# State-space front of a gated cross-attention block on eight cores: projection swept one context half at a time, softplus exponential and logarithm kept in PSUM tile by tile

## The chip, the cores and the metric

One Trainium2 chip, eight cores. Each core computes one half (256 positions) of one of four sequences. The metric is the device time in microseconds of the slowest of the eight cores.

## The reference

The block has four stages, each adding to `x` (4 x 512 x 512, float32). The change touches the first one alone, a state-space layer whose input is the context (4 x 512 x 256) and whose gate is the layer norm of `x`:

```python
x  = einsum('ed,bld->bel', in_proj_w, ctx)          # projection, 512 channels
u  = silu(conv4(x) + conv_b)                        # causal, depthwise, 4 taps
x_dbl = einsum('ke,bel->bkl', x_proj_w, u)          # 16 + 16 + 16 rows: dt, B, C
delta = softplus(einsum('er,brl->bel', dt_proj_w, dt_lo) + dt_proj_b)
A  = -exp(A_log)
# for each of 512 positions, 16 states for each channel:
state = state * exp(delta * A) + (delta * u) * B
y     = sum over states of state * C
y  = (y + D * u) * silu(layernorm(x))
x  = x + tanh(g) * y
```

After it come a gated feed-forward layer of width 1408, a cross-attention with 16 heads, and a mixture of eight experts with a router of twelve. All is float32; most products are made from high and low parts.

## The kernel before

The program is written by hand for five engine queues (SyncE issues the DMAs, TensorE multiplies, VectorE is DVE, ScalarE is ACT, GpSimd is POOL) with one semaphore for each kind of step. Nothing plans the order: each queue runs in the order in which it is written, and each step waits for the counts it names.

In the state-space stage the 512 channels are four tiles `t` of 128 partitions, with the 512 positions along the free dimension. Its parts in front of the state loop:

- **Projection** (L1346 to L1353): TensorE takes the tiles in the order 0, 1, 3, 2 (`PROJECTED`), and for each of them both halves `k` of the context dimension (`CK` = 2). ScalarE copies each bank to `xpad` (L640).
- **Convolution**: VectorE makes tiles 0, 1 and 2 with one `tensor_scalar` (L965) and three `scalar_tensor_tensor` (L970) each. TensorE makes tile 3 (`PE_CONV`) with diagonal taps (L1358). First the three columns before the core's own positions are scaled by `carry`; for tile 3 GpSimd does that (L505), after it has scaled the feed-forward weights of tile 0 (L492). ScalarE applies the silu (L645, L648); between these it rounds feed-forward weights (L634), for which it waits for a DMA and for L492.
- **x_proj and dt**: TensorE makes `x_dbl` (L1364), ScalarE copies it to `xdbl` (L663), SyncE sends its B rows to memory and fetches them back broadcast to all partitions (`Brow`, L427, four chunks of four rows). TensorE makes the four tiles of dt in banks 0 to 3 (L1369).
- **Gate norm**: VectorE normalises `xz` in four steps (L984). The profile calls this buffer `state`, as it lies where the states lie later.
- **Softplus** as relu(v) - lost + ln(1 + exp(-|v|)), where `lost` is (w - 1) - e for w = 1 + e, a correction for the digits lost in the sum. ScalarE writes |v| (L668, buffer `soft_e`) and e (L675, in place) for all tiles; VectorE the relu of tiles 0 and 1 (L996, `soft_r`), then for each tile w (L1000, `soft_w`) and `lost` (L990, over `soft_e`). ScalarE takes the logarithm (L682, in place) and the relu of tiles 2 and 3 (L684). GpSimd subtracts (L521). The sum `delta` is VectorE's for tiles 0 to 2 (L1012) and GpSimd's for tile 3 (L525). VectorE makes `du` = delta * u (L1007). In the profile `soft_e` and `soft_w` carry the name `drive`, `soft_r` carries `state`: all of them lie in SBUF.

The **state loop** follows: for each of 16 states `n`, ScalarE writes the decay exp(delta * A) of each tile to bank `t` (L713), GpSimd the drive du * B (L536, single tiles for n = 0, pairs of tiles after), and VectorE runs the scan over the positions (L1038), with one addition to `y` for each n (L1026; L1045 for the first). TensorE turns the states, ScalarE weighs them by C (L693). GpSimd's queue holds L521 and L525 in front of the first drive; a drive of n = 0 waits for its `du`. The feed-forward stage starts when the loop is done, and the weights after its first three tiles are requested then.

```python
for t in range(ET):
    magnitude(t + 1) ... ACT.Exp, scale=-1.0        # ScalarE: Abs and Exp of all tiles
for t in range(ET):                                 # ScalarE: Ln of all, Relu of two
for t in range(ET):
    nc.vector.tensor_scalar(soft_w[:, t, :], soft_e[:, t, :], 1.0, None, ALU.add)
    without_one(t)                                  # VectorE: all lost digits first
for t in range(ET - 1):                             # then delta(t) and du(t - 1)
```

Of the kernel before, what the change touches and what calls it, by code (L numbers as in the profile page):

```python
# [29 lines left out]
RELU_ACT = 2  # L30
# [121 lines left out]
def build(nc, small_in, x_own, x_gate, ctxT_in, in_wT, dtT, ffn_w, down_s, value_w, attn_w, expert_w, out):  # L152
# [122 lines left out]
     a_xdps, a_xdbl, a_dt, a_abs, a_relu, a_exp, a_one, a_lost, a_rl, a_ln, a_delta, a_du, a_xdTps, a_xdT, a_relu_act, a_Bout,  # L275
# [3 lines left out]
         "xdps", "xdbl", "dt", "abs", "relu", "exp", "one", "lost", "rl", "ln", "delta", "du", "xdTps", "xdT", "relu_act",  # L279
         "Bout", "decay", "drive", "scan", "turn", "tap", "y", "ysc", "ysum", "gated", "x"))  # L280
    a_delta_pool = sem("a_delta_pool")
# [62 lines left out]

    def delta_ready(eng, t):

        eng.wait_ge(*((a_delta, t + 1) if t < ET - 1 else (a_delta_pool, 1)))
# [49 lines left out]
    with nc.Block() as block:  # L397
# [70 lines left out]
        def _(pool):  # L468
# [13 lines left out]

            pool.wait_ge(ds_loaded, 16)
# [19 lines left out]
            before = xpad[:, PE_CONV, T:T + DC - 1]  # L503
            pool.wait_ge(a_xpad, PROJECTED.index(PE_CONV) + 1)
            nc.gpsimd.tensor_scalar(before, before, carry, 1.0, ALU.mult, ALU.mult).then_inc(a_cut_pool, 1)  # L505
# [12 lines left out]
            for t in range(ET):  # L518
                pool.wait_ge(a_lost, t + 1)
                pool.wait_ge(*((a_relu, t + 1) if t < RELU_ACT else (a_relu_act, t - RELU_ACT + 1)))  # L520
                nc.gpsimd.tensor_tensor(soft_r[:, t, :], soft_r[:, t, :], soft_e[:, t, :], ALU.subtract).then_inc(a_rl, 1)  # L521

            pool.wait_ge(a_rl, ET)
            pool.wait_ge(a_ln, ET)
# [96 lines left out]
        def _(act):  # L621
# [44 lines left out]
            def magnitude(t):  # L666
# [3 lines left out]
            magnitude(0)  # L670
            for t in range(ET):
                if t + 1 < ET:
                    magnitude(t + 1)
                act.wait_ge(a_abs, t + 1)
                nc.scalar.activation(soft_e[:, t, :], soft_e[:, t, :], ACT.Exp, scale=-1.0).then_inc(a_exp, 1)  # L675
# [3 lines left out]
            for t in range(ET):  # L679
                act.wait_ge(a_one, t + 1)  # L680
                act.wait_ge(a_lost, t + 1)
                nc.scalar.activation(soft_w[:, t, :], soft_w[:, t, :], ACT.Ln).then_inc(a_ln, 1)  # L682
                if t + RELU_ACT < ET:
                    nc.scalar.activation(soft_r[:, t + RELU_ACT, :], bank[t + RELU_ACT][:, :], ACT.Relu,  # L684
                                         bias=one("dtb", t + RELU_ACT)).then_inc(a_relu_act, 1)
# [21 lines left out]
            def decays(n, t):  # L707
# [3 lines left out]
                else:  # L711
                    delta_ready(act, t)
# [224 lines left out]
        def _(dve):  # L937
# [50 lines left out]
            def without_one(t):  # L988
                dve.wait_ge(a_one, t + 1)
                nc.vector.scalar_tensor_tensor(soft_e[:, t, :], soft_w[:, t, :], -1.0, soft_e[:, t, :],  # L990
                                               ALU.add, ALU.subtract).then_inc(a_lost, 1)

            for t in range(RELU_ACT):

                dve.wait_ge(a_abs, t + 1)
                nc.vector.tensor_scalar(soft_r[:, t, :], bank[t][:, :], one("dtb", t), 0.0, ALU.add, ALU.max  # L996
                                        ).then_inc(a_relu, 1)
            for t in range(ET):
                dve.wait_ge(a_exp, t + 1)
                nc.vector.tensor_scalar(soft_w[:, t, :], soft_e[:, t, :], 1.0, None, ALU.add).then_inc(a_one, 1)  # L1000
                without_one(t)
            dve.wait_ge(a_u, ET)
            dve.wait_ge(a_wiped, 1)

            def delta_u(t):
                delta_ready(dve, t)
                nc.vector.tensor_tensor(du[:, t, :], delta[:, t, :], u[:, t, :], ALU.mult).then_inc(a_du, 1)  # L1007

            for t in range(ET - 1):
                dve.wait_ge(a_ln, t + 1)  # L1010
                dve.wait_ge(a_rl, t + 1)
                nc.vector.tensor_tensor(delta[:, t, :], soft_w[:, t, :], soft_r[:, t, :], ALU.add).then_inc(a_delta, 1)  # L1012
                if t:
                    delta_u(t - 1)
            for t in (ET - 2, ET - 1):
# [329 lines left out]
        def _(pe):  # L1345

            for n, t in enumerate(PROJECTED):
                for k in range(CK):
                    if n == 0:
                        pe.wait_ge(a_ctx_loaded[k], 32)  # L1350
                    i = nc.tensor.matmul(bank[t][:, :], inw[:, k, t * P:(t + 1) * P], ctxT[:, k, :],
                                         start=(k == 0), stop=(k == CK - 1))
                i.then_inc(a_inproj, 1)  # L1353
# [380 lines left out]
```

## Time and profile before

| | us |
|---|---|
| median of 3 runs | 459.09 |
| lowest and highest of them | 455.97, 459.95 |
| time of the profiled execution | 461.14 |
| its span on the slowest core (core 1) | 459.3 |
| spans of all cores | 450.1 to 459.3 |

The profile is of the slowest core of one execution. Its span runs from the first to the last instruction; the execution's own time is 1.84 us longer than that. It is also 2.05 us above the median of the three runs, so differences are worked out within the profile and then set off from the median.

### The profile page before, as it was taken

Reading aid. Unit: us, or ns where it says so; the run is one execution under the profiler, and the core shown is the slowest. Engines: PE = TensorE matmul, PEld = TensorE weight load, DVE = VectorE, ACT = ScalarE, POOL = GpSimd, SP = SyncE. Lnnn points to the kernel's source line nnn. Section 1 sums busy time; section 2 is a strip of 40 time slices with the busy share of each in tenths; the row PEclk is TensorE's granted clock in tenths of the full one; section 3 lists DMA queues with packets and bytes.
Section 4 is the critical chain, followed back from the end, with each engine's and each line's share of the span. In section 5 each row is a group of like instructions: output and inputs, shape, how many; then the busy total and the mean of one; then the engine's idle time right before and its main releaser. Section 6 shows DMA issues by size and latency. Waiting matters only on the chain.

```text
span 459.3 us, 6264 instructions; the slowest of 8 cores (450.1 to 459.3 us)
## 1 busy us (share of the span) xinstructions
PE 384.9 (84%) x2236; PEld 317.0 (69%) x2236; DVE 339.2 (74%) x498; ACT 256.0 (56%) x398; POOL 281.5 (61%) x175
## 2 busy tenths in 40 slices
PE   5775687777777978989898988989898889499997
PEld 1323555545525967968798887989787679499995
DVE  1889999999986535777677878777787566955353
ACT  3446477777761535463767568666757547143510
POOL 1565899998913468955565766786772346445440
PEclk9897799999976998999899999989999989888888
DMA  8929300000005264421345123221310012333301
GB/s 207 324 103 300 95 0 1 1 0 1 0 1 194 79 176 147 137 70 30 120 151 202 51 69 94 69 68 49 120 65 0 2 30 109 138 137 137 139 1 46
DMA packets 9103, 42.08 MB, mean 92 GB/s; under 512 B 976, under 2 KB 1104, under 8 KB 7408
## 3 DMA queue, kind: packets, MB, share of 16 engines
q1 hardware_dynamic: 9072, 41.68, 28.1%
q8 instruction: 18, 0.29, 0.3%
q14 instruction: 13, 0.11, 0.1%
HBM read 41.12 MB, written 0.56 MB: 91 GB/s over the span
## 4 chain that ended last, share of the span: by engine, by line
DVE 35%; PE 35%; issue 12%; ACT 8%; POOL 5%; DMA 4%; SPq 1%; DVEq 0%; ACTq 0%; POOLq 0%
PE bank L356 13%; PE bank L1643 8%; DVE state L1038 8%; DMA f_raw<-ffn_w 4%; PE bank L1453 4%; DVE c_kms L1091 2%; DVE y L1026 2%; DVE c_max L1163 2%; DVE c_pT L1105 2%; DVE c_kss L1087 2%; POOL f_w L498 2%; PE bank L1502 2%; PE bank L1559 2%; DVE c_nmax L1168 2%; ACT f_w L634 2%
## 5 line engine op out<-in xcount | busy, mean ns | idle before, releaser
L536 POOL TENSOR_TENSOR drive<-du,Brow 128x1024 f32<-128x1024 f32 (+1 forms) x34 | 75.8, 2266 | 3.4 <-DVE state L1038 1.7
L1038 DVE TENSOR_TENSOR_SCAN state<-bank,drive 128x512 f32<-128x512 f32 x64 | 72.8, 1191 | 0.0
L582 POOL TENSOR_TENSOR e_w<-e_raw,e_w 128x2048 fp32r<-128x2048 f32 (+1 forms) x9 | 40.9, 4540 | 34.7 <-ACT e_w L849 34.7
L713 ACT ACTIVATE bank<-delta,aneg 128x512 f32<-128x512 f32 x64 | 44.1, 692 | 20.9 <-DVE state L1038 19.3
L1643 PE MATMUL bank<-e_xT,e_w 128*128 128x256 f32 x384 | 51.8, 299 | 0.0
L1643 PEld LDWEIGHTS bank<-e_xT,e_w 128*128 128x128 f32 x384 | 51.2, 211 | 0.7
L384 POOL TENSOR_TENSOR c_w<-c_raw,c_w 128x1024 fp32r<-128x1024 f32 (+1 forms) x24 | 48.6, 2027 | 0.0
L577 POOL TENSOR_SCALAR c_p<-c_p,c_rsum 128x512 f32<-128x512 f32 x32 | 22.7, 723 | 31.7 <-DVE c_rsum L1175 31.7
L1453 PE MATMUL bank<-f_xT,f_w 128*128 128x256 f32 x264 | 35.3, 293 | 6.2 <-POOL f_w L498 6.2
L1453 PEld LDWEIGHTS bank<-f_xT,f_w 128*128 128x128 f32 x264 | 33.7, 197 | 9.1 <-POOL f_w L498 8.2
L1423 PE MATMUL bank<-ident,state 128*128 128x128 f32 x128 | 24.3, 295 | 17.3 <-DVE state L1038 17.3
L1423 PEld LDWEIGHTS bank<-ident,state 128*128 128x128 f32 x128 | 14.7, 144 | 33.9 <-DVE state L1038 27.9
L498 POOL TENSOR_TENSOR f_w<-f_raw,f_w 128x512 fp32r<-128x512 f32 x11 | 21.9, 1995 | 25.6 <-ACT f_w L634 25.6
L830 ACT ACTIVATE c_p<-bank,c_nmax,c_rq 128x512 f32<-128x512 f32 x32 | 24.7, 777 | 19.9 <-DVE c_nmax L1168 19.9
L356 PE MATMUL bank<-e_w,e_hs 128*128 128x512 f32 x96 | 27.5, 446 | 6.3 <-DVE e_hs L1276 6.3
L849 ACT ACTIVATE e_w<-e_raw 128x3072 fp32r<-128x3072 f32 (+1 forms) x10 | 22.6, 2256 | 10.3 <-PE bank L356 9.2
L356 PEld LDWEIGHTS bank<-e_w,e_hs 128*128 128x128 f32 x96 | 20.9, 225 | 10.6 <-DVE e_hs L1276 6.5
L1394 PE MATMUL bank<-v_w_first,ctxT 128*128 128x256 f32 x96 | 24.8, 405 | 3.8 <-ACT c_vraw L704 3.8
L356 PE MATMUL bank<-c_pT,c_vhi 128*128 128x256 f32 x120 | 23.8, 297 | 2.0 <-DVE c_pT L1105 2.0
L356 PE MATMUL bank<-c_w,c_ctx 128*128 128x256 f32 x192 | 25.4, 282 | 0.0
L1528 PE MATMUL bank<-c_xT,c_w 128*128 128x256 f32 x192 | 25.2, 286 | 0.0
L356 PE MATMUL bank<-c_k,c_q 128*128 128x512 f32 x96 | 24.9, 394 | 0.2 <-DVE c_q L1105 0.2
(187 smaller groups left out, 914.4 us busy)
## 6 DMA issues: line engine op xcount, KB each, us to landing
e_raw<-expert_w SPq DMA_DIRECT2D x8, 1536.0 KB, 8.2
f_raw<-ffn_w SPq DMA_DIRECT2D x11, 768.0 KB, 5.1
c_raw<-attn_w SPq DMA_DIRECT2D x16, 512.0 KB, 3.9
Brow<-B_rows SPq DMA_DIRECT2D x4, 1024.0 KB, 10.3
c_raw<-attn_w SPq DMA_DIRECT2D x8, 256.0 KB, 3.2
v_w_first<-value_w SPq DMA_DIRECT2D x1, 1536.0 KB, 16.2
state<-x_gate SPq DMA_DIRECT2D x1, 1024.0 KB, 11.0
ctxT<-ctxT SPq DMA_DIRECT2D x2, 256.0 KB, 3.8
```

The costliest lines, as they stand in the source:

```text
L356: i = nc.tensor.matmul(o, a, m, start=(n == 0), stop=(n == len(steps) - 1))
L384: eng.tensor_tensor(c_w[:, p % 2, 1, at:to], c_raw[:, at:to], c_w[:, p % 2, 0, at:to].bitcast(F32), ALU.subtract).then_inc(c_wlo[w], 1)
L498: nc.gpsimd.tensor_tensor(f_w[:, t % F_SPLIT, 1, 0], f_raw[:, t % F_RAW, 0], f_w[:, t % F_SPLIT, 0, 0].bitcast(F32), ALU.subtract).then_in ...
L536: nc.gpsimd.tensor_tensor(drive[:, n % 2, tiles], du[:, tiles, :], bc(Brow[:, n, :].unsqueeze(1), [P, tiles.stop - tiles.start, S]), ALU.m ...
L582: nc.gpsimd.tensor_tensor(e_w[e % E_SPLIT][:, 1, first:last], e_raw[:, e % E_RAW, first:last], e_w[e % E_SPLIT][:, 0, first:last].bitcast( ...
L713: nc.scalar.activation(bank[t][:, :], delta[:, t, :], ACT.Exp, scale=aneg[:, t * NS + n:t * NS + n + 1]).then_inc(a_decay, 1)
L1038: nc.vector.tensor_tensor_scan(state[:, n % 2, t, :], bank[t][:, :], drive[:, n % 2, t, :], 0.0, ALU.mult, ALU.add).then_inc(a_scan, 1)
L1394: last = nc.tensor.matmul(o[:, j * HW:(j + 1) * HW], ctxT[:, k, tile:tile + P], v_weight(p, k), start=(k == 0), stop=(k == CK - 1))
L1423: i = nc.tensor.transpose(bank[STATE_BANK + j][:, t * P:(t + 1) * P], state[:, n % 2, t, T + j * P:T + (j + 1) * P], ident[:, :])
L1453: i = nc.tensor.matmul(bank[4 + 2 * (t % 2) + which][:, 0:T], f_w[:, t % F_SPLIT, w, which, k * P:(k + 1) * P], f_xT[:, v, k, :], start=(n ...
L1528: i = nc.tensor.matmul(o[:, m * T:(m + 1) * T], weight(p, WQ, k * HW + m * HD, HD)[w], c_xT[:, v, k, :], start=(n == 0), stop=(n == len(ST ...
L1643: last = nc.tensor.matmul(bank[4 + 2 * (e % 2) + which][:, i * T:(i + 1) * T], e_w[e % E_SPLIT][:, w, which, k * EI + i * P:k * EI + (i + ...
```

## The change

It has four parts.

1. The projection's two loops change places: the first context half for tiles 0, 1, 3, 2, then the second half for the same tiles, each of which signals when its second product is done.
2. GpSimd scales the three columns of tile 3 (L505) right after its first constants, in front of the scaling of `ds_gain` and of the feed-forward weights.
3. The softplus goes tile by tile. ScalarE writes |v|, the relu (now its own for all four tiles) and the exponential of a tile in one go, two tiles ahead of the logarithm. The exponential and the logarithm are written to PSUM, to the bank that held the tile's dt. VectorE therefore reads the exponential from PSUM for both of its steps and the logarithm from PSUM for `delta`. It takes `delta` of tile t, then the lost digits of tile t + 2, then `du` of tile t. It makes all four deltas; GpSimd's L525 is gone.
4. On ScalarE the copy of `xdT` comes after the exponential of the last tile, and the copies of the gate (L689) before the last logarithm.

```diff
+            before = xpad[:, PE_CONV, T:T + DC - 1]      # GpSimd, moved ahead of ds_gain and ffn_scaled(0)
+            pool.wait_ge(a_xpad, PROJECTED.index(PE_CONV) + 1)
+            nc.gpsimd.tensor_scalar(before, before, carry, 1.0, ...)
...
-            nc.gpsimd.tensor_tensor(delta[:, ET - 1, :], soft_w[:, ET - 1, :], soft_r[:, ET - 1, :], ALU.add
-                                    ).then_inc(a_delta_pool, 1)
...
+            def exponential(t):                          # ScalarE
                 act.wait_ge(a_dt, t + 1)
                 nc.scalar.activation(soft_e[:, t, :], bank[t][:, :], ACT.Abs, bias=one("dtb", t)).then_inc(a_abs, 1)
+                nc.scalar.activation(soft_r[:, t, :], bank[t][:, :], ACT.Relu, bias=one("dtb", t)).then_inc(a_relu, 1)
                 act.wait_ge(a_abs, t + 1)
+                act.wait_ge(a_relu, t + 1)
+                nc.scalar.activation(bank[t][:, :], soft_e[:, t, :], ACT.Exp, scale=-1.0).then_inc(a_exp, 1)
+            def logarithm(t):
+                act.wait_ge(a_one, t + 1)
+                act.wait_ge(a_lost, t + 1)
+                nc.scalar.activation(bank[t][:, :], soft_w[:, t, :], ACT.Ln).then_inc(a_ln, 1)
+            exponential(0)
+            exponential(1)
+            for t in range(2, ET):
+                logarithm(t - 2)
+                exponential(t)
             ... xdT copy ...
+            logarithm(ET - 2)
             ... two zgate copies ...
+            logarithm(ET - 1)
...
+            def lost_digits(t):                          # VectorE
+                dve.wait_ge(a_exp, t + 1)
+                nc.vector.tensor_scalar(soft_w[:, t, :], bank[t][:, :], 1.0, None, ALU.add).then_inc(a_one, 1)
                 dve.wait_ge(a_one, t + 1)
+                nc.vector.scalar_tensor_tensor(soft_e[:, t, :], soft_w[:, t, :], -1.0, bank[t][:, :],
                                                ALU.add, ALU.subtract).then_inc(a_lost, 1)
-            for t in range(RELU_ACT):
-                nc.vector.tensor_scalar(soft_r[:, t, :], bank[t][:, :], one("dtb", t), 0.0, ALU.add, ALU.max)
+            def step_size(t):
+                dve.wait_ge(a_ln, t + 1)
+                dve.wait_ge(a_rl, t + 1)
+                nc.vector.tensor_tensor(delta[:, t, :], bank[t][:, :], soft_r[:, t, :], ALU.add).then_inc(a_delta, 1)
+            lost_digits(0)
+            lost_digits(1)
+            for t in range(ET):
+                step_size(t)
+                if t + 2 < ET:
+                    lost_digits(t + 2)
                 delta_u(t)
...
-            for n, t in enumerate(PROJECTED):            # TensorE
-                for k in range(CK):
-                    if n == 0:
-                        pe.wait_ge(a_ctx_loaded[k], 32)
+            for k in range(CK):
+                pe.wait_ge(a_ctx_loaded[k], 32)
+                for t in PROJECTED:
                     i = nc.tensor.matmul(bank[t][:, :], inw[:, k, t * P:(t + 1) * P], ctxT[:, k, :],
                                          start=(k == 0), stop=(k == CK - 1))
+                    if k == CK - 1:
+                        i.then_inc(a_inproj, 1)
```

## Rows read from the trace of the kernel before

**Rows 1.** Spans and granted clocks of the slowest and the fastest core.

```profile
core 1: 459.3 us, clock 0.923
...
core 5: 450.1 us, clock 0.947
```

**Rows 2.** Chain that ended last, 31 to 64: start us, us, what.

```profile
31.46 4.20 DVE state L984 x4
...
52.49 1.26 DVE state L1038 x2
...
57.56 2.04 DVE state L1038 x2
```

**Rows 3.** Stretch of the loop: us, then busy PE, PEld, DVE, ACT, POOL.

```profile
67.80:134.40 66.60, 50.38 (x226) 33.68 (x226) 66.58 (x66) 49.09 (x76) 57.97 (x26) 0.98 0.00 1
```

**Rows 4.** Timeline of the first 24 us: start us, us, engine, line, instruction.

```profile
4.63 2.07 PE L1351 MATMUL bank<-ctxT,inw 128*128 128x512 f32 x2 [4.63 <-DMA inw<-in_wT]
...
7.80 8.27 PE L1351 MATMUL bank<-ctxT,inw 128*128 128x512 f32 x14 [1.10 <-DMA inw<-in_wT]
...
10.52 0.34 PEld L1351 LDWEIGHTS bank<-ctxT,inw 128*128 128x128 f32 x1 [0.52 <-issue]
10.61 0.60 ACT L640 ACTIVATE xpad<-bank 128x512 f32<-128x512 f32 x1
...
11.38 0.34 PEld L1351 LDWEIGHTS bank<-ctxT,inw 128*128 128x128 f32 x1 [0.52 <-issue]
...
12.05 0.19 PEld L1351 LDWEIGHTS bank<-ctxT,inw 128*128 128x128 f32 x1 [0.34 <-issue]
...
12.48 0.19 PEld L1351 LDWEIGHTS bank<-ctxT,inw 128*128 128x128 f32 x1 [0.24 <-issue]
...
18.18 1.49 ACT L634 ACTIVATE f_w<-f_raw 128x1536 fp32r<-128x1536 f32 x1 [2.66 <-POOL f_raw L492]
...
20.18 1.03 DVE L962 TENSOR_SCALAR xpad<-xpad,small 128x3 f32<-128x3 f32 x1 [0.89 <-ACT xpad L640]
```

**Rows 5.** Timeline of the softplus and the first drives, 24 to 64.

```profile
31.75 0.69 ACT L668 ACTIVATE drive<-bank,small 128x512 f32<-128x512 f32 x1 [1.27 <-PE bank L1369]
...
38.13 1.39 POOL L521 TENSOR_TENSOR state<-state,drive 128x512 f32<-128x512 f32 x1 [3.25 <-DVE drive L990]
...
38.42 1.64 DVE L990 SCALAR_TENSOR_TENSOR drive<-drive 128x512 f32<-128x512 f32 x1
...
45.88 1.60 POOL L525 TENSOR_TENSOR delta<-drive,state 128x512 f32<-128x512 f32 x1
```

**Rows 6.** Timeline of POOL, 56.5 to 58.5.

```profile
54.88 4.67 POOL L536 TENSOR_TENSOR drive<-du,Brow 128x1024 f32<-128x1024 f32 x2
```

**Rows 7.** Groups by form, DVE, whole span: busy us, mean ns, idle before.

```profile
L1105 DVE TENSOR_TENSOR c_pT<-bank,c_pT 128x512 fp32r<-128x512 f32 x30 | 19.3, 681 | 3.3 <-ACT c_pT L764 2.9
...
L1026 DVE SCALAR_TENSOR_TENSOR y<-bank,xdT,y 128x512 f32<-128x512 f32 x16 | 11.5, 718 | 0.8 <-PE bank L1423 0.8
...
L996 DVE TENSOR_SCALAR state<-bank,small 128x512 f32<-128x512 f32 x2 | 1.4, 736 | 0.0
```

**Rows 8.** Single lines up to 64 us: duration ns min/median/max, first and last start.

```profile
L990 DVE SCALAR_TENSOR_TENSOR drive<-drive x4: 693/1636/1642, 37.4 to 42.4; 128x512 f32<-128x512 f32 x4
...
L1000 DVE TENSOR_SCALAR drive<-drive x4: 408/414/420, 36.9 to 42.0; 128x512 f32<-128x512 f32 x4
...
L1007 DVE TENSOR_TENSOR du<-delta,u x4: 678/1746/1750, 46.3 to 50.8; 128x512 f32<-128x512 f32 x4
...
L536 POOL TENSOR_TENSOR drive<-du,Brow x8: 1263/2028/2357, 48.1 to 61.8; 128x512 f32<-128x512 f32 x4, 128x1024 f32<-128x1024 f32 x4
```

**Rows 9.** Groups by form, ACT, whole span.

```profile
L713 ACT ACTIVATE bank<-delta,aneg 128x512 f32<-128x512 f32 x64 | 44.1, 692 | 20.9 <-DVE state L1038 19.3 <-DVE delta L1012 1.6
```

**Rows 10.** Tile Brow up to 64 us: its DMA issues and their landing.

```profile
L427 SPq DMA_DIRECT2D Brow<-B_rows x4: 337/430/611, 32.1 to 33.5; - x4
...
DMA to landing us min/median/max: 4.6/10.3/16.0
```

More of the change, by code:

```diff
@@ L274, in build @@
     (a_A, a_neg, a_diag, a_inproj, a_xpad, a_cut, a_conv, a_convd, a_u, a_zstats, a_zaggr, a_zveps, a_zrstd, a_zn, a_zT, a_zgate,
[L275 removed]
+     a_xdps, a_xdbl, a_dt, a_abs, a_relu, a_exp, a_one, a_lost, a_rl, a_ln, a_delta, a_du, a_xdTps, a_xdT, a_Bout,
      a_decay, a_drive, a_scan, a_turn, a_tap, a_y, a_ysc, a_ysum, a_gated, a_x) = (
@@ L278, in build @@
         ("A", "neg", "diag", "inproj", "xpad", "cut", "conv", "convd", "u", "zstats", "zaggr", "zveps", "zrstd", "zn", "zT", "zgate",
-         "xdps", "xdbl", "dt", "abs", "relu", "exp", "one", "lost", "rl", "ln", "delta", "du", "xdTps", "xdT", "relu_act",
+         "xdps", "xdbl", "dt", "abs", "relu", "exp", "one", "lost", "rl", "ln", "delta", "du", "xdTps", "xdT",
          "Bout", "decay", "drive", "scan", "turn", "tap", "y", "ysc", "ysum", "gated", "x"))
-    a_delta_pool = sem("a_delta_pool")
     a_zsilu, a_cut_pool, a_wiped = sem("a_zsilu"), sem("a_cut_pool"), sem("a_wiped")
@@ L480, in _ @@
             nc.gpsimd.tensor_scalar(gqk[:, :], gqk[:, :], SCALE, 1.0, ALU.mult, ALU.mult).then_inc(c_const, 1)
+            before = xpad[:, PE_CONV, T:T + DC - 1]
+            pool.wait_ge(a_xpad, PROJECTED.index(PE_CONV) + 1)
+            nc.gpsimd.tensor_scalar(before, before, carry, 1.0, ALU.mult, ALU.mult).then_inc(a_cut_pool, 1)
             pool.wait_ge(ds_loaded, 16)
@@ L501, in _ @@
             ffn_scaled(0)
-            before = xpad[:, PE_CONV, T:T + DC - 1]
-            pool.wait_ge(a_xpad, PROJECTED.index(PE_CONV) + 1)
-            nc.gpsimd.tensor_scalar(before, before, carry, 1.0, ALU.mult, ALU.mult).then_inc(a_cut_pool, 1)
             ffn_scaled(1)
@@ L663, in _ @@
             nc.scalar.activation(xdbl[:, :], bank[4][0:XD, :], ACT.Copy).then_inc(a_xdbl, 1)
-            def magnitude(t):
+            def exponential(t):
                 act.wait_ge(a_dt, t + 1)
                 nc.scalar.activation(soft_e[:, t, :], bank[t][:, :], ACT.Abs, bias=one("dtb", t)).then_inc(a_abs, 1)
[L670 to L673, printed above, removed]
+                nc.scalar.activation(soft_r[:, t, :], bank[t][:, :], ACT.Relu, bias=one("dtb", t)).then_inc(a_relu, 1)
                 act.wait_ge(a_abs, t + 1)
-                nc.scalar.activation(soft_e[:, t, :], soft_e[:, t, :], ACT.Exp, scale=-1.0).then_inc(a_exp, 1)
+                act.wait_ge(a_relu, t + 1)
[9 more added lines that the diff above has]
+                exponential(t)
             act.wait_ge(a_xdTps, 1)
@@ L678, in _ @@
                                  ).then_inc(a_xdT, 1)
[L679 to L685, printed above, removed]
+            logarithm(ET - 2)
             for j in range(TT):
@@ L711, in decays @@
                 else:
-                    delta_ready(act, t)
+                    act.wait_ge(a_delta, t + 1)
                 nc.scalar.activation(bank[t][:, :], delta[:, t, :], ACT.Exp,
@@ L985, in _, with delta_u @@
                                         ALU.subtract, ALU.mult).then_inc(a_zn, 1)
-            def without_one(t):
+            def lost_digits(t):
+                dve.wait_ge(a_exp, t + 1)
+                nc.vector.tensor_scalar(soft_w[:, t, :], bank[t][:, :], 1.0, None, ALU.add).then_inc(a_one, 1)
                 dve.wait_ge(a_one, t + 1)
-                nc.vector.scalar_tensor_tensor(soft_e[:, t, :], soft_w[:, t, :], -1.0, soft_e[:, t, :],
+                nc.vector.scalar_tensor_tensor(soft_e[:, t, :], soft_w[:, t, :], -1.0, bank[t][:, :],
                                                ALU.add, ALU.subtract).then_inc(a_lost, 1)
-            for t in range(RELU_ACT):
[L995 to L1001, printed above, removed]
+            def step_size(t):
+                dve.wait_ge(a_ln, t + 1)
+                dve.wait_ge(a_rl, t + 1)
+                nc.vector.tensor_tensor(delta[:, t, :], bank[t][:, :], soft_r[:, t, :], ALU.add).then_inc(a_delta, 1)
+            def delta_u(t):
+                dve.wait_ge(a_delta, t + 1)
+                nc.vector.tensor_tensor(du[:, t, :], delta[:, t, :], u[:, t, :], ALU.mult).then_inc(a_du, 1)
+            lost_digits(0)
+            lost_digits(1)
             dve.wait_ge(a_u, ET)
             dve.wait_ge(a_wiped, 1)
[L1005 to L1015, printed above, removed]
+            for t in range(ET):
+                step_size(t)
+                if t + 2 < ET:
+                    lost_digits(t + 2)
                 delta_u(t)
```

8 lines of the change are left out of this document (1 added, 7 removed).

## The prediction

> **What bounds the kernel now.** I read the spans of the cores first, then the chain that ended last, the timeline of the first 64 us, and the prices of single forms. The profiled execution took 461.14 us with a span of 459.3 on core 1 [rows 1], 2.05 us above the median of the runs, so I work out a difference in it and take that from the median.
>
> In the state loop VectorE is the bound: it is busy 66.58 of 66.60 us [rows 3]. Scans start at 52.49 and those of the second state at 57.56 [rows 2]; from there each of the 16 states takes 5.12 us ((134.4 - 57.56) / 15). The period is the same from the second state on, so nothing in the loop makes up for a late start: **a microsecond by which the scan of the second state comes earlier is a microsecond of the loop's end**, and the feed-forward stage behind it starts when the loop is done and requests most weights only then. The change touches only what lies in front of the loop, so I ask two things: when does VectorE get there, and when are the drives there.
>
> VectorE has no idle time from 31.46, when the gate norm begins, to the first scan at 52.49: 4.20 us of gate norm [rows 2], then 16.8 us of softplus and du. Of these, two relus take 1.4 [rows 7], and four steps L1000 take 0.41 each. L990 takes 0.69 once but 1.64 three times, and L1007 takes 0.68 once and 1.75 at most [rows 8]. The timeline shows why: the 1.64 us one began at 38.42, inside the GpSimd step of 38.13 to 39.52, and ended at 40.06, that is 0.54 us after GpSimd was done [rows 5]. A VectorE step with two inputs in SBUF and a GpSimd step that reads SBUF exclude each other. One that takes one input from PSUM doesn't suffer: 30 of `c_pT` average 0.68 and 16 of L1026 0.72 [rows 7], the latter in the loop, where GpSimd is busy 58 of 66.6 us [rows 3].
>
> **The change part by part.**
>
> *Projection.* Each matmul is issued as two passes, 0.86 us apart at the low level of the clock (10.52 to 11.38) and 0.43 at the high one (12.05 to 12.48) [rows 4]. The first half of the context is there at 4.63, the second at 7.80 [rows 4]. Now the first product waits for the second half with 1.1 us of idle; afterwards four first products come first. If the level rises about where TensorE has worked as long as it had before 12.05 (4.2 us after 7.80), it rises near 8.8: 5 passes low, then 5 high finish tile 0 at 11.1, and ScalarE copies it at 11.2, 0.6 us later than 10.61 [rows 4]. The last tile is done at 13.7 instead of about 16. What does that do to the end? VectorE starts 0.6 later on tiles 0 and 1, but it idled 0.89 us before the third tile's columns at 20.18, because ScalarE stood in its queue behind L634, and that behind a DMA and L492 [rows 4]. So neither the late nor the early projections move 20.18: I take 0, and the cover is 0.89 us. If the level stays low until 12.05, tile 0 ends 10 passes after 4.63, at 12.8, its copy is 2.3 late and 1.4 us reach the end; the bounds are 0 and +1.4. The Trainium skill ("TensorE: Matmul & The Clock Gate", Part 1) says that the moment of the rise isn't tied to the kernel's first matmul and varies between runs; by that rule the +1.4 can come up in any run; one profile can't tell.
>
> *Columns of tile 3 on GpSimd.* The wait for the third copy now stands in front of `ds_gain`, both L492 and the roundings. The third copy ends about 13.5, two microseconds ahead of the DMA that let L492 begin near 16.8 (it ends as L634 starts, 18.18 [rows 4], and takes 1.3): hidden, 0. TensorE's convolution begins near 14.5 rather than after L492, which helps nothing, as its silu is queued behind L634; but TensorE then rests and may be at the low level at 28.6 and for dt. The bounds: dt of the four tiles arrived from 31.75 on [rows 5], the last 4.4 later; with the last x_proj and all of dt low they come at about 33.6, 35.3, 37.0, 38.7. I carry both.
>
> *Softplus*, one instruction at a time, on core 1. Prices: VectorE from PSUM 0.66 to 0.74 for w (L996's 0.736; 0.414 was with SBUF), 0.70 for lost, 0.68 for delta [rows 7, 8]; ScalarE 0.69 into PSUM [rows 9] (0.1 less to the next start, as its steps overlap); GpSimd's L521 1.38.
> - ScalarE: |v|, relu, e of tile 0 from 31.75 to 33.7, of tile 1 to 35.6. Both are ready when the gate norm ends at 35.6, and the two relus (1.4) are off VectorE.
> - VectorE: w and lost of tiles 0 and 1 by 38.4. GpSimd's L521: tile 0 37.1 to 38.5, tile 1 to 39.9.
> - ScalarE: Ln 0 37.1, e of tile 2 done 39.6, Ln 1 40.2, e of tile 3 done 42.0. VectorE: delta 0 at 38.6 to 39.3; it waits 0.4 for e; lost 2 done 41.1. du 0 finds GpSimd idle, 41.0 to 41.7; GpSimd's tile 2, then waiting, ends 42.9.
> - VectorE: delta 1, lost 3 done 43.7, du 1 44.3; GpSimd's tile 3 ends 45.4. delta 2 45.0; du 2, behind GpSimd, 45.95. ScalarE did `xdT`, Ln 2, the gate, and Ln 3 by 44.6, the decays after it; delta 3 46.6.
> - Drives: GpSimd, rid of L525 (1.60 at 45.88 [rows 5]), begins at 45.4 instead of 48.1 [rows 8]; it waits for du 2 and ends at 47.2; du 3 ends at 47.75. Then 49.0, 50.25, 51.5 at 1.26 each, the first pair 2.33 more: 53.85.
> VectorE is thus free for scans 4.7 us earlier (47.8 against 52.49), but scans of the second state must wait for their pair until 53.9. Now the first pair runs from 54.88 to 57.2 [rows 6], hardly ahead of VectorE; afterwards GpSimd is late by 1 us. 57.56 - 53.9 = **3.6 us gained**. The second pair (56.2) and the next (58.5) come in time. Low-level dt costs little, as only tiles 0 and 1 matter: e of tile 1 ends at 37.4, VectorE waits 0.4. I take 0.3 off.
>
> What this uncovers: `Brow`'s first chunk must be there at 45.4. It was issued at 32.1 and the fastest landed 4.6 us later, the median 10.3 (42.4) [rows 10]: hidden by at least 3 us here. The move of `xdT` to 42.2 delays the first value product and the D terms on TensorE; these end near 48.5, and y's first copy needs them at 50.2: 1.7 us of cover. With dt cold they would still end by 50.
>
> Sum: -3.6 + 0.3 = -3.3, in the profiled execution 457.8, against the median **455.8 us**.
>
> **The rivals.**
> - *Nothing holds GpSimd back, VectorE sets the loop's entry.* If drives and subtractions run at 1.26 to 1.38 without a wait, the pair is there by 53 and the scans follow VectorE: -4.7, **454.4**. For it: VectorE did set the entry before. Against: du 2 and du 3 fall into GpSimd's steps by my times.
> - *GpSimd goes first at each du.* du 0 and L521 of tile 2 become ready within 0.1 us of each other (41.03 and 41.17). If GpSimd wins there, du 0 ends at 43.1, everything behind it 1.4 later, less 0.1 where its own step no longer waits: gain 2, **457.1**. The Trainium skill ("SBUF — State Buffer", SBUF: two separate sides) has the pair of ports as a lock that goes to whichever step starts first, for the whole instruction; that makes this a matter of 0.1 us, and the pair L521 and L990 at 38.13 and 38.42 agrees.
> - *The front eats it.* The cold projection (+1.4 on the core that counts, +2.3 on one without cover) with the previous case: gain 0 to 1, **458.5**.
> - *Slower, by the clock of the last stages.* Core 1 ran at a granted clock of 0.923 and took 459.3; core 5 at 0.947 took 450.1 [rows 1]: at most 0.38 us for each 0.001. What the change shifts is when eight cores reach their dense products together. If the slowest core's clock falls by 0.009 the gain is gone; at 0.02 the time is 4.3 above before, **463**. Nothing shows that an earlier start does this; it could go as well the other way.
>
> **How the numbers follow.** Forecast (-4.3 to -2.5) 0.50; VectorE-bound or better 0.20; GpSimd first 0.15; front eats it 0.09; slower 0.06. The range reaches from the VectorE-bound case to the eaten front: 453.6 to 458.9. A measurement here tells about 1%, 4.6 us, from no change: faster by more holds the second case and the edge of the first, 0.23; slower by more is part of the last, 0.05; within it 0.72.
>
> **What the profile after would show.** Right: VectorE's subtraction for lost at 0.70 in all four places and w at 0.66 to 0.74; no relu and no L525; du once or twice long; the first drive near 45.5; scans of the second state held by GpSimd near 54; the loop's period still 5.12. Wrong: a lost step above 1 us (PSUM doesn't free it), the third tile's columns later than 20.2 without a later DMA, scans waiting for TensorE or for `Brow`, or the loop's start gained and the stages behind it longer.

## The result and the profile after

The changed kernel took 453.69 us (median of 9 runs, 453.03 to 454.56), the kernel before 457.62 beside it (9 runs, median). The ratio is 0.992, with a 95% interval of 0.9894 to 0.9945: 3.7 us less, between 2.5 and 4.9. A second measurement, on another chip, gave 0.9935 (0.9923 to 0.9947), 3.0 us less. The forecast was 3.3 less. Its level, 455.8, was above the measured one by 2.1, of which 1.5 is that the median of before itself came out at 457.62 with more runs instead of 459.09. The level lies inside the stated range by only 0.1 us (its lower end was 453.6), and by level alone it would be nearer the rival's 454.4 (VectorE sets the loop's entry). The rows below decide against that rival, not the level.

The profiled execution of the changed kernel took 453.27 us. First the cores: span and mean granted clock, which answer to [rows 1].

```profile
core 0: 451.0 us, clock 0.921
core 1: 451.4 us, clock 0.920
...
core 5: 449.4 us, clock 0.944
```

Core 1 is 7.9 us shorter than before, twice what the runs say. The timeline parts this: VectorE's first step after the state loop stood at 136.05 and stands at 132.45, 3.6 us earlier. The other 4.3 us lie behind the loop, where no instruction is changed. One profile can't separate these from scatter: over the eight cores the stretch behind the loop averages 319.3 us in the profile of before, 317.7 in this one and 320.4 in the second profile of the changed kernel. I therefore compare stretches in front of that point.

**The front**, timeline of core 1 up to 24.4 us (start, duration, engine, line, instruction), answering to [rows 4].

```profile
9.57 0.34 PEld L1340 LDWEIGHTS bank<-ctxT,inw 128*128 128x128 f32 x1 [0.52 <-issue]
...
10.15 0.19 PEld L1340 LDWEIGHTS bank<-ctxT,inw 128*128 128x128 f32 x1 [0.24 <-issue]
...
11.70 0.60 ACT L629 ACTIVATE xpad<-bank 128x512 f32<-128x512 f32 x1 [2.04 <-PE bank L1340]
...
16.15 2.67 POOL L490 TENSOR_TENSOR f_raw<-f_raw,ds_gain 128x512 f32<-128x512 f32 x2
...
17.73 6.06 DVE L963 SCALAR_TENSOR_TENSOR u<-xpad,small,u 128x512 f32<-128x512 f32 x3
...
19.00 1.49 POOL L496 TENSOR_TENSOR f_w<-f_raw,f_w 128x512 fp32r<-128x512 f32 x1 [0.18 <-ACT f_w L623]
...
20.46 2.78 POOL L383 TENSOR_TENSOR f_w<-f_raw,f_w 128x1024 fp32r<-128x1024 f32 x1
...
24.32 0.21 DVE L955 TENSOR_SCALAR xpad<-xpad,small 128x3 f32<-128x3 f32 x1
```

TensorE's passes go from 0.86 us apart to 0.43 near 10, the high level of its clock, and the first copy is 1.1 us later than before. Then something happens that the forecast didn't have: both weight tiles had landed, GpSimd worked from 16.15 to 23.2 almost without a gap, and VectorE's three convolution steps of tile 1 took 6.06 us. The third tile's columns stand at 24.32 (20.18 before). Tile 2 then met fewer of GpSimd's steps. The convolution steps of tiles 1 and 2 before, and of tile 2 after:

```profile
15.18 3.51 DVE L970 SCALAR_TENSOR_TENSOR u<-xpad,small,u 128x512 f32<-128x512 f32 x3
...
22.73 5.18 DVE L970 SCALAR_TENSOR_TENSOR u<-xpad,small,u 128x512 f32<-128x512 f32 x3
```

```profile
25.14 3.36 DVE L963 SCALAR_TENSOR_TENSOR u<-xpad,small,u 128x512 f32<-128x512 f32 x3
```

So the gate norm began at 32.05, 0.6 us later than at 31.46 [rows 2].

**The softplus**, the same timeline, 34 to 52 us, answering to [rows 5] and [rows 6].

```profile
34.01 0.69 ACT L658 ACTIVATE drive<-bank,small 128x512 f32<-128x512 f32 x1 [2.22 <-PE bank L1359]
...
37.66 1.27 POOL L516 TENSOR_TENSOR state<-state,drive 128x512 f32<-128x512 f32 x1 [2.20 <-DVE drive L986]
...
38.60 0.69 DVE L986 SCALAR_TENSOR_TENSOR drive<-drive,bank 128x512 f32<-128x512 f32 x1
...
39.20 0.68 DVE L992 TENSOR_TENSOR delta<-bank,state 128x512 f32<-128x512 f32 x1
...
41.60 0.68 DVE L996 TENSOR_TENSOR du<-delta,u 128x512 f32<-128x512 f32 x1
41.76 1.66 POOL L516 TENSOR_TENSOR state<-state,drive 128x512 f32<-128x512 f32 x1 [1.12 <-DVE drive L986]
...
45.44 1.04 DVE L996 TENSOR_TENSOR du<-delta,u 128x512 f32<-128x512 f32 x1
...
47.17 1.00 DVE L996 TENSOR_TENSOR du<-delta,u 128x512 f32<-128x512 f32 x1
...
54.18 2.34 DVE L1028 TENSOR_TENSOR_SCAN state<-bank,drive 128x512 f32<-128x512 f32 x2 [0.73 <-ACT bank L706]
```

The step L986 at 38.60 begins inside GpSimd's step of 37.66 to 38.93 and takes 0.69; its counterpart, which began inside a GpSimd step in the same way, took 1.64 [rows 5]. The L992 of tile 1, at 42.20, lies wholly inside GpSimd's step of 41.76 to 43.42 and takes 0.68. Now the same steps as groups, answering to [rows 8]: duration min/median/max in ns.

```profile
L984 DVE TENSOR_SCALAR drive<-bank x4: 678/686/692, 36.2 to 42.8; 128x512 f32<-128x512 f32 x4
...
L986 DVE SCALAR_TENSOR_TENSOR drive<-drive,bank x4: 686/688/689, 36.9 to 43.5; 128x512 f32<-128x512 f32 x4
...
L992 DVE TENSOR_TENSOR delta<-bank,state x4: 683/684/693, 39.2 to 46.4; 128x512 f32<-128x512 f32 x4
...
L996 DVE TENSOR_TENSOR du<-delta,u x4: 684/843/1043, 41.6 to 47.2; 128x512 f32<-128x512 f32 x4
...
L525 POOL TENSOR_TENSOR drive<-du,Brow x10: 1269/2364/2374, 45.9 to 63.3; 128x1024 f32<-128x1024 f32 x6, 128x512 f32<-128x512 f32 x4
```

Twelve steps with a PSUM input lie between 0.68 and 0.69 us. Eight of them run while GpSimd is at work; of the four L986 only the one at 38.60 does. The four du have both inputs in SBUF, and all of them meet GpSimd. Where GpSimd was first, du takes 1.00 and 1.04; where du was first (41.60 and 44.12), it takes 0.68 and GpSimd's L516 takes 1.65 instead of 1.27. The first drive starts at 45.9 instead of 48.1.

Then GpSimd holds the loop for one state. Its timeline, 53 to 54:

```profile
51.71 4.68 POOL L525 TENSOR_TENSOR drive<-du,Brow 128x1024 f32<-128x1024 f32 x2
```

The first pair of drives ends near 54.05 and the scan of the second state starts at 54.18, after 0.73 us of idle time. The profile puts this idle time down to ScalarE's L706, but that row is the decay of tile 3, started at 53.49; the scan needs the decay of tile 0, which was issued at 49.49. The name is that of the event that came last, the drive is what was needed; on core 0 of the second profile the same wait, 0.71 us, is put down to GpSimd's L525. The scan stood at 57.56 before [rows 2]: 3.4 us gained in the face of a gate norm 0.6 later, so **the stretch from the gate norm to this scan went from 26.1 to 22.1 us**.

One number carries this through the experiments: from the first gate norm step to VectorE's first weighted addition to y, read from each core's timeline. On the eight cores it was 28.33 to 28.41 before and is 24.29 to 24.38 after, a spread of 0.1, where times of whole executions spread by several. Most other kernels repeat as well; in e3, e4, e6 and e10 single cores differ from the rest by 0.15 to 0.45. From that addition to the end of the loop it takes 76.0 to 76.3 us in all kernels: the loop gives nothing back and adds nothing.

### The profile page after: what moved, and what is told of

It is laid out like the page before. It is cut to its first block, busy times and chain, and to the rows that moved or that the text cites. A ratio compares the mean times of both kernels' runs of the same rounds, so it can differ in the third digit from the quotient of the medians.

```text
span 451.4 us, 6268 instructions; the slowest of 8 cores (449.4 to 451.4 us)
## 1 busy us (share of the span) xinstructions
PE 384.5 (85%) x2236; PEld 312.9 (69%) x2236; DVE 333.5 (74%) x497; ACT 256.3 (57%) x400; POOL 280.5 (62%) x174
## 4 chain that ended last, share of the span: by engine, by line
PE 35%; DVE 34%; issue 12%; ACT 10%; POOL 6%; DMA 2%; DVEq 0%; SPq 0%; ACTq 0%; POOLq 0%
PE bank L350 12%; PE bank L1633 8%; DVE state L1028 8%; POOL f_w L496 3%; DVE u L963 3%; DVE c_kms L1081 3%; ACT f_w L623 2%; DVE c_max L1153 2%; DVE y L1016 2%; DVE c_pT L1095 2%; DVE c_kss L1077 2%; PE bank L1443 2%; PE bank L1492 2%; POOL f_raw L490 2%; DVE c_nmax L1158 2%
## 5 line engine op out<-in xcount | busy, mean ns | idle before, releaser
L525 POOL TENSOR_TENSOR drive<-du,Brow 128x1024 f32<-128x1024 f32 (+1 forms) x34 | 75.5, 2275 | 1.9 <-DVE state L1028 1.3
L706 ACT ACTIVATE bank<-delta,aneg 128x512 f32<-128x512 f32 x64 | 44.0, 689 | 20.9 <-DVE state L1028 20.4
L566 POOL TENSOR_SCALAR c_p<-c_p,c_rsum 128x512 f32<-128x512 f32 x32 | 22.7, 724 | 31.6 <-DVE c_rsum L1165 31.6
L496 POOL TENSOR_TENSOR f_w<-f_raw,f_w 128x512 fp32r<-128x512 f32 x11 | 22.5, 2043 | 28.2 <-ACT f_w L623 28.1
L1443 PEld LDWEIGHTS bank<-f_xT,f_w 128*128 128x128 f32 x264 | 32.5, 191 | 10.5 <-POOL f_w L496 9.4
L842 ACT ACTIVATE e_w<-e_raw 128x3072 fp32r<-128x3072 f32 (+1 forms) x10 | 22.5, 2255 | 11.2 <-PE bank L350 10.2
L1518 PE MATMUL bank<-c_xT,c_w 128*128 128x256 f32 x192 | 27.3, 303 | 0.0
L1518 PEld LDWEIGHTS bank<-c_xT,c_w 128*128 128x128 f32 x192 | 25.7, 212 | 0.6 <-ACT c_xT L757 0.2
```

What stands on the lines that cost most here:

```text
L496: nc.gpsimd.tensor_tensor(f_w[:, t % F_SPLIT, 1, 0], f_raw[:, t % F_RAW, 0], f_w[:, t % F_SPLIT, 0, 0].bitcast(F32), ALU.subtract).then_in ...
L525: nc.gpsimd.tensor_tensor(drive[:, n % 2, tiles], du[:, tiles, :], bc(Brow[:, n, :].unsqueeze(1), [P, tiles.stop - tiles.start, S]), ALU.m ...
L706: nc.scalar.activation(bank[t][:, :], delta[:, t, :], ACT.Exp, scale=aneg[:, t * NS + n:t * NS + n + 1]).then_inc(a_decay, 1)
L1443: i = nc.tensor.matmul(bank[4 + 2 * (t % 2) + which][:, 0:T], f_w[:, t % F_SPLIT, w, which, k * P:(k + 1) * P], f_xT[:, v, k, :], start=(n ...
L1518: i = nc.tensor.matmul(o[:, m * T:(m + 1) * T], weight(p, WQ, k * HW + m * HD, HD)[w], c_xT[:, v, k, :], start=(n == 0), stop=(n == len(ST ...
```

## The experiments

Twelve runs, each compared with the kernel before on its own chip. The columns: ratio of the times with its interval; then means over the eight cores of one profiled execution (start of the third tile's columns, start of the gate norm, the stretch from there to the first weighted addition to y).

| kernel | ratio (95%) | third columns | gate norm | gate norm to y |
|---|---|---|---|---|
| before | | 20.8 | 31.5 | 28.35 |
| changed | 0.992 (0.9894 to 0.9945) | 22.5 | 32.3 | 24.35 |
| after_again | 0.9935 (0.9923 to 0.9947) | 21.9 | 31.8 | 24.37 |
| e1_front | 1.003 (1.001 to 1.005) | 21.3 | 31.8 | 28.46 |
| e2_softplus | 0.9931 (0.9908 to 0.9954) | 21.2 | 31.8 | 24.29 |
| e3_projection | 1.0002 (0.9985 to 1.0018) | 21.5 | 31.9 | 28.37 |
| e4_sbuf | 1.0017 (0.9992 to 1.0043) | 21.9 | 31.7 | 28.27 |
| e5_old_order | 0.9943 (0.9923 to 0.9963) | 22.0 | 32.0 | 24.51 |
| e6_exp_psum | 1.0007 (0.999 to 1.0024) | 22.3 | 32.1 | 27.83 |
| e10_log_psum | 0.9943 (0.9908 to 0.9978) | 21.6 | 31.6 | 24.90 |
| e7_conv_psum | 0.9886 (0.987 to 0.9902) | 20.8 | 28.8 | 24.32 |
| e8_conv_order | 0.9843 (0.9827 to 0.9859) | 20.1 | 27.3 | 25.23 |
| e8_again | 0.9865 (0.9843 to 0.9887) | 19.9 | 27.2 | 25.24 |
| e9_tile_projection | 0.9829 (0.9801 to 0.9857) | 18.4 | 25.5 | 25.23 |

The start of the loop and the time don't agree to the last microsecond. The first weighted addition comes 6.7 us earlier than before in e7 and 9.1 in e9, while the time fell by 5.2 and 7.9; in e2 it is 3.7 and 3.2. In eleven of the thirteen profiles the time gains less, or loses more, than the start of the loop does, by up to 1.4 us. There is one profile of before, so part of this is its scatter; where the rest goes, behind the loop, isn't shown.

**The changed kernel again.**

> The changed kernel once more, as the mark for the runs beside it. It was 3.7 us below before (2.5 to 4.8); theory P and my forecast expect the same again, from the gate norm to the first addition to y 24.3 to 24.4 us.

24.37 us, and 3.0 us below before.

**Which part of the change gains?** The front part alone, its projection alone, and the softplus part alone:

```diff
 e1_front: the kernel before, and
+            for k in range(CK):
+                pe.wait_ge(a_ctx_loaded[k], 32)
+                for t in PROJECTED: ...          # as changed
+            (GpSimd) tile 3's columns ahead of ds_gain
 e3_projection: the kernel before, and the projection's loops alone
 e2_softplus: the changed kernel, with the projection's loops and GpSimd's columns of before
```

> The kernel before with the front part of the change alone: the projection swept by context half, and the three columns of tile 3 scaled early on GpSimd. My forecast had this at 0. The trace after shows the third tile's columns and the gate norm later than before (24.32 against 20.18, 32.05 against 31.46 on core 1; the gate norm 0.8 us later in the mean of the cores). Theory F (the front part costs time: the first copy is a microsecond later, and GpSimd's weight steps then fall on the convolution): gate norm 0.6 to 1.0 later than before, time 0.5 to 1 us above before. Rival D (the shift was the weights' DMAs, which differ from one execution to the next): gate norm as before within 0.3, time within 0.5 of before.

> The kernel before with the projection's loops exchanged and nothing else. Tells which half of the front part costs. If the late first copy does it: as e1_front, gate norm 0.6 to 1.0 later. If it is GpSimd's moved columns, which here still stand behind the first weight step: as before. Under D both are as before.

> The changed kernel without the front part: projection tile by tile and GpSimd's columns in their old place, softplus as changed. From the start of the gate norm to the first addition to y the changed kernel takes 24.4 us where before took 28.35. Theory F: this is the whole gain and the front part lost 0.8, so 4.0 to 4.5 us below before, and faster than the changed kernel by 0.5 to 1. Rival D: the same time as the changed kernel, 3.7 below before.

The softplus part has the whole gain: 24.29 us alone, and 0.9931. That is 3.2 us, less than the 4.0 to 4.5 of theory F, and the same as the changed kernel's 0.9935 beside the same kernel before, as rival D has it. The front part alone is slower by 1.4 us (0.5 to 2.3), as F has it and more, and its projection alone comes out at 1.0002, though both delay the first copy alike: VectorE's first columns start at 12.0 and 12.3 in the mean of the cores, at 11.1 before. The gate norm is 0.4 and 0.5 later than before in these profiles, but also 0.4 later in e2, which has the old front. So its start scatters by what the front part might cost, and the two profiles of the changed kernel (0.8 and 0.3 later) lie within that too. Neither theory is settled by these three: that the front part costs something when it stands alone is shown by e1's time, that it costs 0.8 in the changed kernel isn't.

**Order, relus, or PSUM?** The changed kernel with its buffers in SBUF, and with the old order:

```diff
 e4_sbuf
-            nc.scalar.activation(bank[t][:, :], soft_e[:, t, :], ACT.Exp, scale=-1.0)
+            nc.scalar.activation(soft_e[:, t, :], soft_e[:, t, :], ACT.Exp, scale=-1.0)
-            nc.scalar.activation(bank[t][:, :], soft_w[:, t, :], ACT.Ln)
+            nc.scalar.activation(soft_w[:, t, :], soft_w[:, t, :], ACT.Ln)
             (VectorE reads soft_e and soft_w instead of bank[t])
 e5_old_order
             ScalarE: exponential(0..3), xdT, logarithm(0..3), gate
             VectorE: lost_digits(0..3), then step_size(t) and delta_u(t - 1)
```

> The changed kernel with exponential and logarithm written back to SBUF, in place as before; order of steps, the relu on ScalarE and the front part stay as changed. Theory P (the gain comes from VectorE's inputs in PSUM, which don't wait for GpSimd): lost and delta wait for GpSimd again, one of them 1.6 us where it was 0.7 at three to five places, and the first addition to y comes 2 to 3 us later than in the changed kernel; time 1 to 2 us below before. Rival O (order and the relus make the gain): within 0.5 us of the changed kernel, 3.2 to 3.7 below before.

> The changed kernel with the order of before in the softplus: all exponentials, then all logarithms on ScalarE; all lost digits first, then delta and du on VectorE, GpSimd's steps unchanged; PSUM, relu on ScalarE, all four deltas on VectorE and the front part stay. With everything in SBUF the new order gained 0.1 us. Theory 1 (PSUM alone makes the gain): gate norm to first y 24.3 to 24.8, time as the changed kernel. Theory 2 (PSUM needs the order too, as only with it du finds GpSimd idle and the logarithms come early): 25.5 to 26.5, so 1 to 2 us above the changed kernel.

This is the sharpest result of the study. With all that is new in order and division of work but the buffers in SBUF, nothing is left: 28.27 us and 1.0017. With PSUM and the old order, nearly all is there: 24.51 and 0.9943. So the order (in e4 with the relus and the fourth delta, which moved as well) gives 0.1 us in SBUF, and 0.15 in PSUM. I had expected e4 to keep 1 to 2 us of the gain in time, and theory 1 of e5, PSUM alone, holds. What VectorE's steps cost in it, core 7, min/median/max in ns:

```profile
L984 DVE TENSOR_SCALAR drive<-drive x4: 415/730/1393, 36.1 to 44.5; 128x512 f32<-128x512 f32 x4
...
L986 DVE SCALAR_TENSOR_TENSOR drive<-drive x4: 691/691/693, 36.5 to 45.0; 128x512 f32<-128x512 f32 x4
...
L992 DVE TENSOR_TENSOR delta<-drive,state x4: 685/1752/1761, 39.5 to 49.6; 128x512 f32<-128x512 f32 x4
...
L996 DVE TENSOR_TENSOR du<-delta,u x4: 683/1160/1641, 42.3 to 51.3; 128x512 f32<-128x512 f32 x4
```

In the new order `lost` never waits for GpSimd, though it reads SBUF alone here. The others do: two w, three of the four delta and two du. Before, it was three of the four `lost`, one of the three delta (1.75) and three of the four du (1.75). The new order moved waits from one step to another, and the stretch stayed as long.

**Which buffer?** The square is filled by one buffer in PSUM at a time:

```diff
 e6_exp_psum:  Exp to bank[t], Ln back to soft_w  (lost reads PSUM, delta doesn't)
 e10_log_psum: Exp back to soft_e, Ln to bank[t]  (delta reads PSUM, lost doesn't)
```

> The changed kernel with the exponential alone in PSUM; the logarithm goes back to SBUF, so lost reads one input from PSUM and delta reads two from SBUF. Gate norm to first y is 24.4 us with both in PSUM and 28.3 with neither. If each step that meets GpSimd costs about 1 us: three of the four deltas meet one (in the run with neither, three took 1.75), so 27 to 27.5. Rival: it is lost alone, which hands each tile on to GpSimd, that counts: 24.4 to 25.

> The fourth of a square: the changed kernel with the logarithm alone in PSUM, the exponential back in SBUF, so delta reads one input from PSUM and lost reads two from SBUF. From gate norm to first y: both in PSUM 24.4, exponential alone 27.8, neither 28.3. If the two parts add up, the logarithm gives 3.4 to 3.5 and this takes 24.8 to 25.0. If each needs the other (a lost step that waits for GpSimd lets the next subtraction, and then delta or du, meet again), it takes 26 to 28. The time goes with it: 3 or more us below before, or 0 to 2.

| gate norm to y, us | Ln in SBUF | Ln in PSUM |
|---|---|---|
| Exp in SBUF | 28.27 | 24.90 |
| Exp in PSUM | 27.83 | 24.35 |

The logarithm gives 3.4 to 3.5, the exponential 0.4 to 0.55, and they add up: the 24.8 to 25.0 expected of e10 came out as 24.90, while e6 came out 0.3 above its 27 to 27.5. The time says the same: 1.0007 without the logarithm in PSUM, 0.9943 with it alone, which is 2.6 us below before where 3 or more were expected. The row that carries it is `delta`, in e6 (core 3) and then in e10 (core 4):

```profile
L992 DVE TENSOR_TENSOR delta<-drive,state x4: 684/1751/1757, 38.9 to 48.9; 128x512 f32<-128x512 f32 x4
```

```profile
L992 DVE TENSOR_TENSOR delta<-bank,state x4: 683/684/692, 40.3 to 47.7; 128x512 f32<-128x512 f32 x4
```

Three deltas at 1.75 instead of 0.68 cost e6 3.2 us, and the last two du another 1.25 (1.65 and 1.64 instead of 1.04 and 1.00). Against that, VectorE no longer waits 0.7 us for the drives, and the first two scans take 0.2 less. The other side of the square is w, not `lost`: in e10 (core 4), with the exponential in SBUF, `lost` takes 0.69 in all four places, and w, which costs 0.41 when undisturbed, 0.41, 1.04, 1.02 and 0.90.

```profile
L984 DVE TENSOR_SCALAR drive<-drive x4: 411/956/1042, 36.9 to 43.9; 128x512 f32<-128x512 f32 x4
```

```profile
L986 DVE SCALAR_TENSOR_TENSOR drive<-drive x4: 691/693/693, 37.3 to 44.8; 128x512 f32<-128x512 f32 x4
```

The square holds for the new order. Which buffer carries the gain in the old order, where `lost` was the step that waited, wasn't run.

**Does the rule hold elsewhere?** The three `scalar_tensor_tensor` steps of each convolution are VectorE steps with both inputs in SBUF too, and the front is where the changed kernel lost time.

```diff
 e7_conv_psum: the changed kernel, and
-                c = nc.vector.tensor_scalar(u[:, t, :], xpad[:, t, 0:S], ...)
+                c = nc.vector.tensor_scalar(bank[t][:, :], xpad[:, t, 0:S], ...)
-                    c = nc.vector.scalar_tensor_tensor(u[:, t, :], xpad[...], one(...), u[:, t, :], ...)
+                    c = nc.vector.scalar_tensor_tensor(bank[t][:, :], xpad[...], one(...), bank[t][:, :], ...)
 e8_conv_order: e7, and on ScalarE
-            projected(0..2) convolved(0) ffn_hi(0) projected(3) convolved(1) ffn_hi(1) convolved(3) convolved(2)
+            projected(0..3) convolved(0) convolved(1) ffn_hi(0) convolved(3) convolved(2) ffn_hi(1)
             and on GpSimd ffn_lo(1) behind the gate norm's power and the wiping of u
 e9_tile_projection: e8 with the projection tile by tile, as before
```

> The changed kernel, with VectorE's convolutions of tiles 0, 1 and 2 accumulated in their PSUM banks instead of u. On core 1 after, six of nine steps L963 took 1.65 to 2.7 us instead of 0.75, beside GpSimd's weight steps. Theory P (one input in PSUM is enough to be free of GpSimd): all near 0.75, the gate norm starts near 28.5 to 29.5 instead of 32.3, time 3 to 4 us below the changed kernel. Rival (the weights' DMA and ScalarE's queue set it): the third tile's columns wait for the copy behind the first weight rounding, gate norm within 1 us of the changed kernel.

The nine steps in e7, core 6, and in the changed kernel, core 1, min/median/max in ns:

```profile
L963 DVE SCALAR_TENSOR_TENSOR bank<-xpad,small,bank x9: 754/756/757, 13.2 to 24.6; 128x512 f32<-128x512 f32 x9
```

```profile
L963 DVE SCALAR_TENSOR_TENSOR u<-xpad,small,u x9: 750/752/2711, 13.2 to 27.7; 128x512 f32<-128x512 f32 x9
```

All nine at 0.755, none above 0.757, and at least six of them ran while a GpSimd step did. The gate norm starts at 28.8 instead of 31.8 to 32.3, as theory P has it. The time goes from 457.12 to 454.65 beside each other, 2.5 us where 3 to 4 were expected.

> As the previous kernel, and ScalarE copies all four projections and does the silu of tiles 0 and 1 before it rounds weights; the second rounding comes after the last silu, and GpSimd's two steps on it after the gate norm's power and the wiping of u. Theory P with the DMA out of the way: third columns near 19, gate norm near 27, time 5 to 6 us below the changed kernel. Rival: GpSimd's two late weight steps (3.7 us) push the softplus's subtractions, or Brow comes too late, and it is no better than the previous kernel.

> The kernel with convolutions in PSUM and the weight roundings later, as the mark for the next one: ratio to before 0.984, gate norm 27.3 in the mean of the cores, 25.2 us from there to the first y.

> The same with the projection tile by tile, as before. In the changed kernel the later first copy was hidden or not, by core; here VectorE runs without a wait from the first copy to the gate norm, so the first copy counts in full. Theory F (the sweep by context half delays the first copy by about 1 us): the first columns 0.8 to 1.2 us earlier, gate norm 26.2 to 26.6, time 0.5 to 1.2 us below the kernel beside it. Rival (the last copy, or the clock's level, matters more): gate norm the same or later, as tile 1 and tile 2 then wait for their projections.

e8 gains another 1.5 us at the gate norm, which starts near 27 as expected, and gives 0.9 back: the stretch behind it takes 25.2. The time is 3.8 us below the changed kernel beside it (453.37 against 457.12), where 5 to 6 were expected. The 0.9 is found in the gate norm's four steps, which read and write SBUF alone, in e8 (core 4):

```profile
27.84 1.12 POOL L509 TENSOR_SCALAR u<-u,small 128x1024 f32<-128x1024 f32 x1
28.92 1.29 POOL L496 TENSOR_TENSOR f_w<-f_raw,f_w 128x512 fp32r<-128x512 f32 x1
30.18 2.39 POOL L383 TENSOR_TENSOR f_w<-f_raw,f_w 128x1024 fp32r<-128x1024 f32 x1
```

```profile
27.89 5.15 DVE L976 TENSOR_SCALAR state<-state,mean_var,rstd 128x256 f32<-128x256 f32 x4 [1.15 <-POOL rstd L506]
```

GpSimd has three steps here where two stood, and the gate norm takes 5.15 instead of 4.20 us, on every core of e8 and e9. `Brow` didn't come late: GpSimd began its first drive at 42.60, right behind its last subtraction.

e9 settles the projection where e1 and e3 couldn't. VectorE now runs almost without a wait from the first copy on, and with the projection tile by tile the first columns start at 11.1 instead of 12.3, the third at 18.4 instead of 19.9, and the gate norm at 25.5 instead of 27.2. That is 1.7 us, more than I expected, of which 1.3 is the first copy. The times beside each other are 451.43 and 453.32; the two ratios differ by about as much as their intervals allow by chance, so the profiles carry this more than the times. So the sweep by context half costs when nothing hides it. e9 is the best version: 0.9829 (0.9801 to 0.9857), 7.9 us below before, 4 to 5 more than the change.

## Why the prediction was right, and where its steps were not

- *What bounds the kernel, and that the loop passes a shift on in full.* Right: 76.0 to 76.3 us from the first weighted addition to the loop's end in every kernel. The time of the whole followed the start of the loop too, mostly a little less than in full.
- *Steps with one PSUM input don't wait for GpSimd.* Right, and shown: 8 of 8 after that ran beside GpSimd, 9 of 9 in e7, at least six of them beside GpSimd, and e4, where they lose it, has no gain. The rule of the Trainium skill ("SBUF — State Buffer", Who interferes with whom) that a VectorE instruction with at most one SBUF input, outside the two-port modes, doesn't contend with GpSimd agrees with the 0.69 us at 38.60.
- *Where in the softplus the gain lies.* The argument leaned on `lost` (three at 1.64) and on du. The runs say otherwise. `lost` took 0.69 in all four places in e4 and e10 as well, where it reads SBUF alone: the new order by itself keeps it away from GpSimd, and `delta` waits instead. The exponential's place, which then decides what w costs, gives 0.4 to 0.55 us; the logarithm's, which frees `delta`, gives 3.4. The schedule priced every one of these steps as free of GpSimd and so had the sum, but the argument didn't say which step the sum hangs on. I also counted the two relus moved to ScalarE as a gain of 1.4 on VectorE: e4 has them moved and gains 0.1 in the stretch.
- *The times of the schedule.* The gate norm was taken at 31.46 and came at 32.05. Less this 0.59, lost of tile 3 was forecast for 43.7 and came at 43.6, du of tile 3 for 47.75 and came at 47.6, GpSimd's first drive for 45.4 and came at 45.3, and the scan of the second state for 53.9 and came at 53.6. That GpSimd would hold that scan was right, with VectorE free 0.73 us before it, as was that du of tiles 2 and 3 would be the ones that wait (1.04 and 1.00).
- *The softplus term of the sum.* Forecast -3.6 and +0.3 for a late dt, measured -4.0, so the term was 0.7 too small. dt did come late, at 34.01 (31.75 before [rows 5]), with TensorE at the low level: a granted clock of 0.50 from 24 to 31 us where before it was 1.00. The forecast's colder case had this. VectorE waited 0.29 and 0.38 us for exponentials.
- *The front term.* Forecast 0, with 0.89 us of cover. This step failed in its reasoning. The clock's rise was put at 8.8 and came near 10, and the first copy came 1.1 late, not 0.6. It didn't use up the cover: convolution steps came to stand beside GpSimd's weight steps. Part of that is VectorE's shift, and part that GpSimd's second L490 followed the first without a wait, where before it waited for its DMA until 19.92; these profiles don't say how much is which. The moved columns on GpSimd were hidden as forecast; the distance that the forecast called two microseconds is 3.3 by its own times (13.5 and 16.8). I had looked for the wait that ends at 20.18 and not asked which GpSimd steps the shifted VectorE steps would meet, although the same exclusion was the whole argument for the softplus. In the changed kernel the loss is 0.3 to 0.8 us at the gate norm, within the scatter; in e9 against e8, where the convolutions no longer wait for GpSimd, it is 1.7, and most of that is the late first copy itself.
- *The rivals.* GpSimd first at du of tile 0: the two were 0.16 us apart (41.60 and 41.76), VectorE won, and on none of the eight cores did a du take more than 1.05 us. VectorE-bound entry: no, the scan of the second state waited 0.73 us. The front eats it: no, that scan came 3.4 us earlier with the front changed. Slower by the clock of the last stages: nothing of it; core 1 had 0.920 against 0.923.

So the forecast of 3.3 less agrees with the measured 3.7 and 3.0 partly by luck: the softplus stretch gained 0.7 more than its term, and the rest of the kernel gave 0.3 to 1.0 back. That the front part is what gave it back isn't shown, as e2 has the old front, gained 4.06 in the stretch and 3.2 in time.

## What to carry to other kernels

Where VectorE and GpSimd both work on SBUF, count what a VectorE step with two SBUF inputs costs from its own row (0.69 or 1.75 us here), and put one input of it into a PSUM bank that is free, if a producer (here ScalarE) can write it there at no extra cost: that was the gain, and reordering without it gained 0.1 us. Counting inputs doesn't do for `tensor_scalar` steps: w has one input, and with it in SBUF it still took 1.04 and 1.39 us beside GpSimd in e4 instead of 0.41. After every shift of one of the two engines, ask which steps of the other it will now meet, also where there is slack. Then judge parts of a change by a stretch that repeats on all cores to 0.1 us, as intervals of whole executions were 0.2 to 0.7 per cent wide here.

## What the runs showed of the hardware

- Writing to PSUM doesn't slow ScalarE: the exponential takes 0.60 us into PSUM and 0.62 from SBUF into SBUF, the logarithm 0.58 to 0.60 and 0.63. I had taken 0.69, from L713 [rows 9], which has a scale read for each partition.
- The price of w moves the other way: 0.41 us from SBUF and 0.69 from PSUM; but in e4, beside GpSimd, two of the four from SBUF took 1.04 and 1.39.
- A convolution's first step (one input in SBUF) takes 0.55 us into SBUF when undisturbed and 0.82 into PSUM; beside GpSimd the one into SBUF took 1.57.
